# A decoder block on 8 cores: pairwise maximum read from PSUM, part of the pairwise minimum on GpSimd, and a new hand-written order

## The chip, the cores and the metric

The kernel runs on the eight cores of one Trainium2 chip. Each core takes four of the 32 sequences and runs the same program; no data goes between cores. The metric is the time of the slowest core in microseconds (us). The engines of a core are named as in the profile: PE (TensorE), DVE (VectorE), ACT (ScalarE), POOL (GpSimd) and SP (SyncE, here the queue of most DMAs).

## The reference

One decoder layer over x and ctx, both 32 x 128 tokens x 128 channels: a gated linear mixer with a post-norm, a sparse cross attention of 16 heads (8 channels each) with a post-norm, and a quantised feed-forward layer with a post-norm.

```python
H, E = (N_HEADS, D_K)
Q = (queries @ Wq + bq).reshape(B, L, H, E).transpose(0, 2, 1, 3)
K = (keys @ Wk + bk).reshape(B, L, H, E).transpose(0, 2, 1, 3)
V = (values @ Wv + bv).reshape(B, L, H, E).transpose(0, 2, 1, 3)
scores = jnp.einsum('bhqe,bhke->bhqk', Q, K) / jnp.sqrt(jnp.asarray(E, (scores_dtype := Q.dtype)))
if L > 32:
    top_k = max(16, L // 4)
    top_vals, top_idx = jax.lax.top_k(scores, top_k)
    sparse = jnp.full_like(scores, -jnp.inf)
    bi = jnp.arange(B)[:, None, None, None]
    hi = jnp.arange(H)[None, :, None, None]
    qi = jnp.arange(L)[None, None, :, None]
    scores = sparse.at[bi, hi, qi, top_idx].set(top_vals)
A = jax.nn.softmax(scores, axis=-1)
context = jnp.einsum('bhqk,bhke->bhqe', A, V)
context = context.transpose(0, 2, 1, 3).reshape(B, L, H * E)
return context @ Wo + bo
...
x = _layernorm(x + _L0_attn_ref(x, L0_attn_norm_scale, L0_attn_conv_w, L0_attn_conv_b, L0_attn_in_proj_w, L0_attn_dt_bias, L0_attn_head_mix, L0_attn_out_proj_w), axis=-1)
x = _layernorm(x + _L0_xattn_ref(x, ctx_1024, ctx_1024, L0_xattn_Wq, L0_xattn_bq, L0_xattn_Wk, L0_xattn_bk, L0_xattn_Wv, L0_xattn_bv, L0_xattn_Wo, L0_xattn_bo), axis=-1)
x = _layernorm(x + _L0_ffn_ref(x, L0_ffn_w1, L0_ffn_b1, L0_ffn_w2, L0_ffn_b2), axis=-1)
return x
```

Of each row of 128 scores the softmax keeps the 32 largest (`k`); the change touches how these are found. A core has 4 sequences x 16 heads x 128 such rows.

## The kernel before

A core's attention is cut into 32 units (`UNITS`), each two heads of one sequence: 128 queries x 256 scores. A unit goes through these steps:

- `scores` (PE) makes 128 x 256 scores in the PSUM bank `ps_scores`; always in its first 256 columns. `scores_copy` (ACT) copies them into one of 8 slots of `sc_sb`. `scores(u)` waits for the copy of unit u-1, since it writes the same columns.
- `highs` and `lows` (DVE, helper `halves`, L906) work on a batch of two units (`BATCH = 2`; batches 1, 2-3, 4-5, ..., 30): one 128 x 256 operation makes the larger of each pair (column i, column i+64), one makes the smaller. Both go into `split`, the highs in its first 64 columns of a head, the lows in the other 64.
- `top` (DVE, L873 and L893) has four rounds for each unit, each giving 8 of the 32 largest of each head: a MAX8 and, in all rounds but the last, a MATCH_REPLACE8 (with its MATCH_VALUE_LOAD) that strikes out what was found. Rounds 0 and 1 look at the 64 highs alone, rounds 2 and 3 at highs and lows, 128 columns. The 16 largest highs are sure to be among a row's 32 largest, so that `lows` are not needed before round 2. `top.9` in the order is unit 2, round 1.
- `gaps` and `falls` (POOL, L792, L802) subtract the 32nd and the first value from the 256 scores. From the gaps PE and ACT make the mask: `turn_gaps` (PE, transposes), `signs` (ACT, sign and its square), `rank` (PE), `barred` (ACT). `weigh` and `bar_rest` (PE) add falls and mask in `ps_probsT`, `exps` (ACT) takes the exponential, `times_v` (PE) multiplies with V.

Around these 32 units lie the mixer of sequence 0 (before the first unit), the mixers of sequence 1 and of 2-3 (between units, spread over all engines) and the output stages of three groups of sequences, the last of which follows the last unit.

The order is one hand-planned list, `ORDER`, of steps such as `highs.8` or `top.40`. Each engine walks the same list and carries out the steps that are its own, in that order; there is no other scheduling. Semaphores (`scores_copied`, `highs_made`, `lows_made`, `topk_done`, ...) hold an instruction until its input is there, and whatever stands behind it on its engine waits too. `warm.n` and `idle.n` are PE steps without use for the result: `WARM[n]` or `IDLE[n]` matmuls of 128 x 256 bf16 on a constant tile (`half`), to keep TensorE active. Before, there are 69 of the first kind (30 of them after all other work) and 56 of the second. `q_copy` (ACT) makes four copies, one per 32 partitions, in a row.

Of the kernel before, what the change touches and what calls it, by code (L numbers as in the profile page):

```python
# [95 lines left out]
def head_masks():  # L96
# [23 lines left out]
    q_copy.0 clip_xn.2 top.2 scores.1 conv.2 top.3 scores_copy.1 gaps.0 conv_sigmoid.1 highs.1 lows.1 scores.2 top.4  # L120
    silu.1 conv_exp.2 falls.1 top.5 project_dt.1 project_values.1 scores_copy.2 top.6 dt_exp.1 scores.3 v_copy.1
    dt_cap.1 project_kv.1 softplus.1 top.7 rope.1 scores_copy.3 cum.1 k_copy_low.1 scores.4 highs.2 project_gate.1
    lows.2 turn_gaps.0 scores_copy.4 cap_cum.1 top.8 signs.0 decay.1 top.9 vin.1 gate_exp.1 decays.1 conv_cap.2
# [1859 lines left out]
```

## Time and profile before

| what | value |
|---|---|
| time, median of 3 runs | 135.59 us (134.73 to 135.96) |
| profiled execution, slowest core (core 1) | span 130.4 us |
| the other cores' spans | 129.3 to 129.9 us |
| time outside the span (median less span) | about 5.2 us |
| first unit's scores (first round of `top`) | about 17 us into the span |
| last `top` instruction | about 118 us |

The span is what the profile's instructions cover on the slowest core. A profiled instruction has a start and a duration; neighbours on one engine can overlap at their ends, so that the distance from one start to the next is less than the duration. "Idle" ahead of an instruction is put down to what released it.

### The profile page before, as it was taken

Reading aid. Unit: us, or ns where it says so; the run is one execution under the profiler, and the core shown is the slowest. Engines: PE = TensorE matmul, PEld = TensorE weight load, DVE = VectorE, ACT = ScalarE, POOL = GpSimd, SP = SyncE. Lnnn points to the kernel's source line nnn. Section 1 sums busy time; section 2 is a strip of 40 time slices with the busy share of each in tenths; the row PEclk is TensorE's granted clock in tenths of the full one; section 3 lists DMA queues with packets and bytes.
Section 4 is the critical chain, followed back from the end, with each engine's and each line's share of the span. In section 5 each row is a group of like instructions: output and inputs, shape, how many; then the busy total and the mean of one; then the engine's idle time right before and its main releaser. Section 6 shows DMA issues by size and latency. Waiting matters only on the chain.

```text
span 130.4 us, 3314 instructions; the slowest of 8 cores (129.3 to 130.4 us)
## 1 busy us (share of the span) xinstructions
PE 115.2 (88%) x793; PEld 90.0 (69%) x793; DVE 115.5 (89%) x735; ACT 107.2 (82%) x350; POOL 77.4 (59%) x177
## 2 busy tenths in 40 slices
PE   5799988965788889798989999998989998797999
PEld 3477756744677568585778878686668966685777
DVE  5447578999999999999999999999999999999542
ACT  3267998997998999979988797989879999997641
POOL 7853464677759798775388824465765765741010
DMA  2892000000000000000000000000000000010001
GB/s 66 175 281 88 3 3 3 5 0 0 0 3 5 0 0 3 0 3 0 0 5 0 0 3 8 3 0 0 3 5 0 0 0 3 3 45 0 0 0 40
DMA packets 3068, 2.45 MB, mean 19 GB/s; under 512 B 229, under 2 KB 2794, under 8 KB 3050
## 3 DMA queue, kind: packets, MB, share of 16 engines
q1 hardware_dynamic: 2906, 2.18, 6.4%
q8 instruction: 6, 0.10, 0.3%
q14 instruction: 12, 0.10, 0.2%
q10 hardware_dynamic: 144, 0.07, 0.2%
HBM read 1.99 MB, written 0.26 MB: 17 GB/s over the span
## 4 chain that ended last, share of the span: by engine, by line
DVE 24%; PE 21%; issue 18%; ACT 18%; POOL 13%; DMA 4%; SPq 1%; POOLq 0%; ACTq 0%; DVEq 0%
DVE top L873 10%; DVE split L893 9%; POOL gap L792 4%; POOL fall L802 4%; PE ps_rank L1514 4%; DMA wts<-in_weights 4%; DVE split L906 4%; ACT barredT L1363 3%; PE ps_probsT L1514 3%; PE ps_scores L1514 3%; PE ps_b L1514 3%; PE ps_d L1514 2%; PE ps_rank L1746 2%; PE ps_ctx L1514 2%; ACT prT L1380 2%
## 5 line engine op out<-in xcount | busy, mean ns | idle before, releaser
L873 DVE MAX8 top<-split 128x8 f32<-128x64 f32 (+1 forms) x240 | 47.5, 245 | 0.1
L893 DVE MATCH_REPLACE8 split<-top,split 128x64 f32<-128x64 f32 (+1 forms) x180 | 40.2, 231 | 0.0
L792 POOL TENSOR_TENSOR gap<-sc_sb,top 128x256 f32<-128x256 f32 x31 | 21.0, 679 | 13.0 <-DVE top L873 12.9
L1514 PE MATMUL ps_scores<-kmaskT,qT 128*128 128x256 f32 x62 | 19.8, 401 | 2.0 <-ACT sc_sb L1103 1.1
L802 POOL TENSOR_TENSOR fall<-sc_sb,top 128x256 f32<-128x256 f32 x31 | 19.3, 632 | 1.7 <-PE ps_probsT L1514 1.4
L1514 PE MATMUL ps_probsT<-ident_sb,fall 128*128 128x128 f32 x124 | 19.8, 282 | 0.2
L1514 PEld LDWEIGHTS ps_probsT<-ident_sb,fall 128*128 128x128 f32 x124 | 16.3, 191 | 1.3 <-issue 0.9
L1746 PE MATMUL ps_rank<-ident_sb,gap 128*128 128x128 f32 x62 | 12.4, 282 | 4.7 <-ACT barredT L1363 3.5
L1514 PEld LDWEIGHTS ps_ctx<-vaug,prT 128*128 128x128 f32 x120 | 15.5, 191 | 0.4
L1363 ACT ACTIVATE barredT<-ps_rank,cst 128x256 bf16<-128x256 f32 x31 | 14.6, 472 | 1.2 <-PE ps_rank L1514 1.0
L1514 PE MATMUL ps_ctx<-vaug,prT 128*128 128x9 f32 x120 | 15.0, 243 | 0.0
L1354 ACT ACTIVATE signT<-ps_rank 128x256 bf16<-128x256 f32 x31 | 12.0, 386 | 3.1 <-PE ps_rank L1746 3.1
L906 DVE TENSOR_TENSOR split<-sc_sb 128x256 f32<-128x256 f32 (+1 forms) x32 | 13.7, 454 | 0.6 <-ACT sc_sb L1103 0.6
L893 DVE MATCH_VALUE_LOAD split<-top,split 128x8 f32 x180 | 14.3, 79 | 0.0
L1356 ACT ACTIVATE nonzeroT<-signT 128x256 bf16<-128x256 bf16 x31 | 12.9, 417 | 1.0
L1380 ACT ACTIVATE prT<-ps_probsT 128x256 f32<-128x256 f32 x31 | 11.6, 374 | 1.5 <-PE ps_probsT L1514 1.5
L1746 PEld LDWEIGHTS ps_rank<-ident_sb,gap 128*128 128x128 f32 x62 | 7.0, 142 | 8.3 <-issue 3.6
L1514 PEld LDWEIGHTS ps_scores<-kmaskT,qT 128*128 128x128 f32 x62 | 9.6, 190 | 4.0 <-issue 2.6
L1103 ACT ACTIVATE sc_sb<-ps_scores 128x256 f32<-128x256 f32 x31 | 11.8, 381 | 0.6 <-PE ps_scores L1514 0.2
L1514 PE MATMUL ps_ctx<-half 128*128 128x256 bf16 x56 | 9.6, 273 | 0.0
L1514 PE MATMUL ps_rank<-nonzeroT,by_nonzero 128*128 128x256 bf16 x31 | 8.6, 278 | 1.1 <-ACT nonzeroT L1356 1.0
L1514 PE MATMUL ps_rank<-signT,by_sign 128*128 128x256 bf16 x31 | 8.5, 275 | 0.6 <-ACT signT L1354 0.6
(339 smaller groups left out, 248.3 us busy)
## 6 DMA issues: line engine op xcount, KB each, us to landing
w_sb<-in_w SPq DMA_DIRECT2D x2, 256.0 KB
wts<-in_weights SPq DMA_DIRECT2D x2, 192.0 KB, 5.2
win_sb<-in_in_proj_w SPq DMA_DIRECT2D x1, 256.0 KB, 4.7
cst<-in_late SPq DMA_DIRECT2D x1, 204.5 KB, 5.3
x_sb<-in_x SPq DMA_DIRECT2D x1, 192.0 KB, 6.2
ctx_sb<-in_ctx SPq DMA_DIRECT2D x1, 192.0 KB, 6.6
out<-out_sb SPq DMA_DIRECT2D x1, 128.0 KB, 1.9
out<-out_sb SPq DMA_DIRECT2D x2, 64.0 KB, 1.6
```

The costliest lines, as they stand in the source:

```text
L792: g_.tensor_tensor(gap[:, u % MARKS, :, :], sc_sb[:, s, :, :], top[:, s, :, TOPK - 1:TOPK].broadcast_to([P, HG, S]), ALU.subtract)\
L802: g_.tensor_tensor(fall[:, u % MARKS, :, :], sc_sb[:, s, :, :], top[:, s, :, 0:1].broadcast_to([P, HG, S]), ALU.subtract)\
L873: ins = v.max(top[:, s, j, 8 * r:8 * r + 8], left(j))
L893: ins = v.match_replace(after(j), top[:, s, j, 8 * r:8 * r + 8], left(j), TAKEN)
L906: v.tensor_tensor(split[:, p:p + n, :, at], sc_sb[:, s:s + n, :, 0:HALF], sc_sb[:, s:s + n, :, HALF:S], op).then_inc(q[made], 1)
L1103: return a.activation(out_, in_, ACT.Identity, bias=bias, scale=scale)
L1354: a.activation(signT[:, n, :], ps_rank[:, GAP_AT], ACT.Sign).then_inc(q["signs_made"], 1)
L1356: a.activation(nonzeroT[:, n, :], signT[:, n, :], ACT.Square).then_inc(q["nonzero_made"], 1)
L1363: a.activation(barredT[:, u % MARKS, :], ps_rank[:, RANK_AT], ACT.Relu, bias=rank_from)\
L1380: ins = a.activation(out_, in_, ACT.Exp, scale=SCALE)
L1514: return t.matmul(out_, lhsT, rhs, start=start, stop=stop)
L1746: ins = t.transpose(ps_rank[:, token(j)], gap[:, u % MARKS, j, :], ident)
```

## The change

`lows` of seven batches (1, 3, 5, ..., 13: units 2-3, 6-7, ..., 26-27) go to POOL, as two operations on 32-bit integers: the two halves added as bit patterns into `both`, then the high subtracted as bit pattern, which leaves the bit pattern of the other value. The first waits for the scores' copy alone, the second for `highs`. The other nine `lows` stay on DVE.

`highs`, and the `lows` that stay, now take their first half from PSUM (`ps_scores`) and the second from `sc_sb`. The two units of a batch lie side by side in the bank, so `scores` of a batch's second unit waits for the copy of the first, and `scores` of a batch's first unit waits for `highs` (and `lows` on DVE) of the batch before. Highs have a tile of their own, `high`; the first MATCH_REPLACE8 reads it and writes `split`.

The filling matmuls are 31 `warm` (17 at the start, none behind the last real matmul) and 73 `idle`. The four copies of `q_copy` are four steps (`q_first` to `q_fourth`). `signs_made` counts both of the sign's steps. `ORDER` is a new list throughout.

```diff
+BY_BITS = (1, 3, 5, 7, 9, 11, 13,)
-WARM = (8, 1, 2, 2, 3, 3, 7, 5, 3, 2, 3, 18, 3, 9,)
-TAIL_FROM = 10
-IDLE = (2,) * 28
+WARM = (17, 6, 1, 3, 4,)
+TAIL_FROM = 5
+IDLE = (4, 4, 4, 4, 4, 3, 4, 4, 4, 4, 4, 4, 2, 4, 3, 3, 1, 1, 4, 4, 4,)
...
+        high, both = sb("high", [P, PAIRED, HG, HALF]), sb("both", [P, PAIRED, HG, HALF])
...
+        def scores_at(u):
+
+            return slice(HG * S * (u % BATCH), HG * S * (u % BATCH + 1))
...
+            def lows(u):
+
+                if not by_bits(u):
+                    return
+                which = batch(u)
+                s, p, n = u % SLOTS, u % PAIRED, len(which)
+                g_.wait_ge(q["scores_copied"], which[-1])
+                wait(g_, q["low_bits_made"], lows_at(u)[1] - 1)
+                st.done(g_.tensor_tensor(bits(both[:, p:p + n, :, :]), bits(sc_sb[:, s:s + n, :, 0:HALF]),
+                                         bits(sc_sb[:, s:s + n, :, HALF:S]), ALU.add))
+                st.wait()
+                g_.wait_ge(q["highs_made"], u // BATCH + 1)
+                g_.tensor_tensor(bits(split[:, p:p + n, :, HALF:S]), bits(both[:, p:p + n, :, :]),
+                                 bits(high[:, p:p + n, :, :]), ALU.subtract).then_inc(q["low_bits_made"], 1)
...
-            def halves(u, op, at, made):
+            def halves(u, op, out_, made):
...
-                s, p, n = u % SLOTS, u % PAIRED, len(which)
-                v.tensor_tensor(split[:, p:p + n, :, at], sc_sb[:, s:s + n, :, 0:HALF], sc_sb[:, s:s + n, :, HALF:S],
-                                op).then_inc(q[made], 1)
+                s, n = u % SLOTS, len(which)
+                left = ps_scores[:, HG * S * (u % BATCH):HG * S * (u % BATCH + n)].rearrange(
+                    "p (u j s) -> p u j s", j=HG, s=S)
+                v.tensor_tensor(out_, left[:, :, :, 0:HALF], sc_sb[:, s:s + n, :, HALF:S], op).then_inc(q[made], 1)
...
-                copy(sc_sb[:, u % SLOTS, :, :], ps_scores[:, 0:HG * S].rearrange("p (j s) -> p j s", j=HG))\
+                copy(sc_sb[:, u % SLOTS, :, :], ps_scores[:, scores_at(u)].rearrange("p (j s) -> p j s", j=HG))\
...
+                if split_in_two(u) and u % BATCH == 1:
+
+                    wait(t, q["scores_copied"], u - 1)
                 else:
-                    t.wait_ge(q["scores_copied"], u - 1)
-                mm(ps_scores[:, 0:HG * S], qT[:, b, quadrant, :],
+
+                    t.wait_ge(q["highs_made"], (u + 1) // BATCH)
+                    wait(t, q["lows_made"], lows_read(u))
+                mm(ps_scores[:, scores_at(u)], qT[:, b, quadrant, :],
```

The list itself tells a reader little; three places of the resulting instruction order are shown.

DVE before, from `highs` of units 8-9 to `highs` and `lows` of units 10-11 (L906 is the pairwise operation, the last row holds two of them; L873 is MAX8, L893 is MATCH_REPLACE8, L975 the mixer's scan):

```order
L975 SCALAR_TENSOR_TENSOR cdr<-keepc,cc 128x7 [waits mixer_other_cc_ready]
L906 TENSOR_TENSOR split<-sc_sb 128x4x64 [waits topk_done,scores_copied]
L873 MAX top<-split 128x8 [waits highs_made]
L873 MAX top<-split 128x8
L893 MATCH_REPLACE split<-top,split 128x64 [waits dve_steps]
L893 MATCH_REPLACE split<-top,split 128x64 [waits top8_ready]
L873 MAX top<-split 128x8 [waits dve_steps] x4
L873 MAX top<-split 128x8 [waits highs_made]
L873 MAX top<-split 128x8
L893 MATCH_REPLACE split<-top,split 128x64 [waits dve_steps]
L893 MATCH_REPLACE split<-top,split 128x64 [waits top8_ready]
L906 TENSOR_TENSOR split<-sc_sb 128x4x64 [waits topk_done,scores_copied] x2
```

DVE after, from `lows` and `highs` of units 8-9 to `highs` of units 10-11 (L948 is the pairwise operation; L913, L933 and L1019 are the same three as above):

```order
L948 TENSOR_TENSOR split<-ps_scores,sc_sb 128x4x64 [waits topk_done,scores_copied]
L948 TENSOR_TENSOR high<-ps_scores,sc_sb 128x256 [waits topk_done,scores_copied]
L913 MAX top<-split 128x8 [waits dve_steps,low_bits_made]
L913 MAX top<-split 128x8 [waits dve_steps]
L933 MATCH_REPLACE split<-top,split 128x128 [waits dve_steps] x2
L913 MAX top<-high 128x8 [waits highs_made]
L913 MAX top<-high 128x8
L933 MATCH_REPLACE split<-top,high 128x64 [waits dve_steps]
L933 MATCH_REPLACE split<-top,high 128x64 [waits top8_ready]
L913 MAX top<-split 128x8 [waits dve_steps] x4
L1019 SCALAR_TENSOR_TENSOR cdr<-keepc,cc 128x7 [waits mixer_other_cc_ready]
L948 TENSOR_TENSOR high<-ps_scores,sc_sb 128x256 [waits topk_done,scores_copied]
```

Between the two batches DVE had the `lows`, two rounds of 64 columns and two bare MAX8 rounds; now it has a round of 128 columns, one of 64, the two bare MAX8 rounds and a short scan, and the `lows` of units 10-11 are gone from this queue.

PE before, from `scores` of unit 10 to `scores` of unit 12 (each 128x256 matmul row on `ps_scores` is one unit; `ps_rank` and `ps_probsT` belong to earlier units):

```order
L1514 MATMUL ps_scores<-kmaskT,qT 128x256 [waits scores_copied,mixer_q_ready]
L1746 MATMUL ps_rank<-ident_sb,gap 128x128 [waits barred_made,gaps_made]
L1746 MATMUL ps_rank<-ident_sb,gap 128x128
L1514 MATMUL ps_ctx<-half 128x256 x2
L1514 MATMUL ps_probsT<-ident_sb,fall 128x128 [waits probsT_copied,falls_made]
L1514 MATMUL ps_probsT<-ident_sb,fall 128x128
L1514 MATMUL ps_scores<-kmaskT,qT 128x256 [waits scores_copied]
L1514 MATMUL ps_probsT<-barredT,bar 128x256 [waits barred_made]
L1514 MATMUL ps_rank<-signT,by_sign 128x256 [waits signs_made]
L1514 MATMUL ps_rank<-nonzeroT,by_nonzero 128x256 [waits nonzero_made]
L1514 MATMUL ps_scores<-kmaskT,qT 128x256 [waits scores_copied,mixer_q_ready]
```

PE after, around `scores` of units 10 and 11:

```order
L1559 MATMUL ps_rank<-signT,by_sign 128x256 [waits signs_made]
L1559 MATMUL ps_rank<-nonzeroT,by_nonzero 128x256 [waits signs_made]
L1559 MATMUL ps_scores<-kmaskT,qT 128x256 [waits lows_made,highs_made,mixer_q_ready]
L1796 MATMUL ps_rank<-ident_sb,gap 128x128 [waits barred_made,gaps_made]
L1796 MATMUL ps_rank<-ident_sb,gap 128x128
L1559 MATMUL ps_scores<-kmaskT,qT 128x256 [waits scores_copied]
L1559 MATMUL ps_probsT<-ident_sb,fall 128x128 [waits probsT_copied,falls_made]
L1559 MATMUL ps_probsT<-ident_sb,fall 128x128
```

The first of a pair now waits for DVE (`highs_made`, `lows_made`), where it waited for ACT's copy; all PE work behind it waits with it.

POOL before, around `gaps` of units 6 and 7 (L792) and the mixer of sequences 2-3:

```order
L792 TENSOR_TENSOR gap<-sc_sb,top 128x256 [waits gaps_turned,topk_done]
L531 TENSOR_TENSOR ra<-v_sb,cst 128x256 [waits mixer_v_copied,late_loaded]
L533 TENSOR_TENSOR rb<-vw_sb,cst 128x256
L536 TENSOR_TENSOR vrot<-ra,rb 128x256 [waits pool_steps]
L548 TENSOR_TENSOR vin<-vrot,dt_ 128x256 [waits mixer_dt_ready,pool_steps]
L792 TENSOR_TENSOR gap<-sc_sb,top 128x256 [waits gaps_turned,topk_done]
L802 TENSOR_TENSOR fall<-sc_sb,top 128x256 [waits probsT_ready,top8_ready]
```

POOL after, the same place, with the two integer operations for the `lows` of units 10-11 (L835, L839; `gaps` are L813, `falls` L823):

```order
L813 TENSOR_TENSOR gap<-sc_sb,top 128x256 [waits gaps_turned,topk_done]
L835 TENSOR_TENSOR both<-sc_sb 128x256 [waits low_bits_made,scores_copied]
L839 TENSOR_TENSOR split<-both,high 128x4x64 [waits highs_made,pool_steps]
L823 TENSOR_TENSOR fall<-sc_sb,top 128x256 [waits probsT_ready,top8_ready]
L552 TENSOR_TENSOR ra<-v_sb,cst 128x256 [waits mixer_v_copied,late_loaded]
L554 TENSOR_TENSOR rb<-vw_sb,cst 128x256
L557 TENSOR_TENSOR vrot<-ra,rb 128x256 [waits pool_steps]
L569 TENSOR_TENSOR vin<-vrot,dt_ 128x256 [waits mixer_dt_ready,pool_steps]
```

The two new rows stand between `gaps` of unit 7 and `falls` of unit 6, and the mixer's four operations (ra to vin) come behind them.

## Rows read from the trace of the kernel before

**Rows 1.** Page, part 1: busy us, share of the span, instructions

```profile
PE 115.2 (88%) x793; PEld 90.0 (69%) x793; DVE 115.5 (89%) x735; ACT 107.2 (82%) x350; POOL 77.4 (59%) x177
```

**Rows 2.** Windows: busy us (instructions) of PE, PEld, DVE, ACT, POOL; granted clock, DMA

```profile
40.00:50.00 10.00, 8.68 (x55) 6.54 (x54) 9.82 (x59) 9.46 (x29) 8.97 (x15) 1.00 0.01 2
...
100.00:110.00 10.00, 9.54 (x75) 7.50 (x74) 10.00 (x71) 9.53 (x34) 6.91 (x13) 1.00 0.00 1
```

**Rows 3.** DVE timeline, unit 1: start us, us, engine, line, operation, shapes, count

```profile
22.04 0.34 DVE L873 MAX8 top<-split 128x8 f32<-128x64 f32 x2
...
22.69 0.34 DVE L873 MAX8 top<-split 128x8 f32<-128x64 f32 x2
...
23.34 0.48 DVE L873 MAX8 top<-split 128x8 f32<-128x128 f32 x2
...
24.25 0.48 DVE L873 MAX8 top<-split 128x8 f32<-128x128 f32 x2
```

**Rows 4.** The pairwise operation, L906: its group by shape (xcount | busy, mean ns)

```profile
L906 DVE TENSOR_TENSOR split<-sc_sb 128x256 f32<-128x256 f32 x28 | 12.7, 475 | 0.2 <-ACT sc_sb L1103 0.2
```

**Rows 5.** L906 by its line: duration ns min/median/max

```profile
L906 DVE TENSOR_TENSOR split<-sc_sb x32: 274/414/945, 21.5 to 112.5; 128x256 f32<-128x256 f32 x28, 128x128 f32<-128x128 f32 x4
```

**Rows 6.** Timeline, one L906 alone, then two beside a POOL operation

```profile
29.17 0.42 DVE L906 TENSOR_TENSOR split<-sc_sb 128x256 f32<-128x256 f32 x1
29.50 0.42 DVE L975 TENSOR_TENSOR_SCAN fin<-shrink,vin 128x128 f32<-128x128 f32 x1
...
47.62 1.33 DVE L906 TENSOR_TENSOR split<-sc_sb 128x256 f32<-128x256 f32 x2 [0.17 <-ACT sc_sb L1103]
...
47.75 0.91 POOL L533 TENSOR_TENSOR rb<-vw_sb,cst 128x256 f32<-128x256 f32 x1
```

**Rows 7.** DVE timeline: TENSOR_TENSOR from SBUF and from PSUM; TENSOR_SCALAR from both

```profile
8.76 0.29 DVE L522 TENSOR_TENSOR xc<-z,zs 128x128 f32<-128x128 f32 x1 [0.72 <-ACT zs L1111]
...
10.79 0.29 DVE L948 TENSOR_TENSOR ra<-ps_b,cst 128x128 f32<-128x128 f32 x1 [0.23 <-PE ps_b L1514]
...
120.22 0.40 DVE L1023 TENSOR_SCALAR x<-ps_b,nmean,rs 128x128 f32<-128x128 f32 x1
...
120.66 0.23 DVE L1030 TENSOR_SCALAR q<-x 128x128 f32<-128x128 f32 x1
```

**Rows 8.** POOL by shape: 256-column operations with two inputs, count, busy, mean ns

```profile
L792 POOL TENSOR_TENSOR gap<-sc_sb,top 128x256 f32<-128x256 f32 x31 | 21.0, 679 | 13.0 <-DVE top L873 12.9
...
L536 POOL TENSOR_TENSOR vrot<-ra,rb 128x256 f32<-128x256 f32 x1 | 0.8, 789 | 0.1
```

**Rows 9.** Timeline: scores on PE, then their copy on ACT

```profile
25.11 0.67 PE L1514 MATMUL ps_scores<-kmaskT,qT 128*128 128x256 f32 x2 [0.20 <-ACT sc_sb L1103]
...
25.82 0.38 ACT L1103 ACTIVATE sc_sb<-ps_scores 128x256 f32<-128x256 f32 x1
...
47.82 1.04 ACT L1103 ACTIVATE kmaskT<-ps_e,bkmask,vec 128x256 f32<-128x256 f32 x2
```

**Rows 10.** Timeline of the start: PE, then the DVE instructions that waited

```profile
9.11 0.80 PE L1514 MATMUL ps_rank<-xc,win_sb 128*128 128x128 f32 x2
...
15.61 0.49 PE L1514 MATMUL ps_b<-wts,y 128*128 128x128 f32 x2
...
17.34 0.61 DVE L968 SCALAR_TENSOR_TENSOR sc_sb<-ps_scores,rs,bias_scores 128x128 f32<-128x128 f32 x2 [0.69 <-ACT rs L1136]
...
21.52 0.59 DVE L906 TENSOR_TENSOR split<-sc_sb 128x128 f32<-128x128 f32 x2 [0.46 <-ACT sc_sb L1103]
```

**Rows 11.** Timeline of the end

```profile
119.73 0.38 ACT L1380 ACTIVATE prT<-ps_probsT 128x256 f32<-128x256 f32 x1 [0.38 <-PE ps_probsT L1514]
119.82 0.48 DVE L1058 TENSOR_SCALAR pr<-masked,last_rden 128x128 f32<-128x128 f32 x2
...
126.70 3.44 PE L1514 MATMUL ps_rank<-half 128*128 128x256 bf16 x30
...
128.01 0.41 DVE L1011 TENSOR_SCALAR out_sb<-ps_d,mv,rs 128x128 f32<-128x128 f32 x1 [0.30 <-ACT rs L1136]
```

More of the change, by code:

```diff
@@ L120 @@
[L120 to L123, printed above, removed]
-    mixer_residual.1 top.12 k_copy_high.1 scores.5 gate_cap.1 weigh.0 top.10 gaps.1 scores_copy.5 conv_sigmoid.2
@@ new lines @@
+    scores_copy.6 v_attn_copy.1 exps.0 signs.1 scores.3 turn_gaps.0 project_gate.1 weigh.0 scores.4 project_kv.1
+    mixer_residual.1 scores.5 rank.0 idle.1 idle.2 scores.6 bar_rest.0 idle.3 turn_gaps.1 idle.4 mix.1 scores.7
+    ctx_turn.2 weigh.1 rank.1 project_dt.2 conv_cap.2 gate_cap.1 chunk_decay.1 lows.2 highs.4 lows.4 state.1 top.16
+    mx_copy.1 scores_copy.7 ctxT_copy.2 barred.1 dt_exp.2 mixer_sum.1 signs.2 mixer_spread.1 exps.1 mixer_rstd.1
+    top.20 carry_cum.1 top.10 top.13 top.14 gaps.1 seed.1 carry.1 falls.1 falls.2 silu.2 gated.1 gaps.2 top.11
@@ new lines @@
+    mixer_sum.2 project_out.2 top.43 top.53 falls.9 gated.2 gaps.10 setup_wo.0 turn_gaps.10 weigh.9 bar_rest.9
+    times_v.8 rank.10 fold.0 times_v.9 turn_gaps.11 signs.10 mixer_spread.2 top.47 top.49 highs.14 top.56 top.60
+    mixer_mean.2 gaps.11 lows.14 mixer_offset.2 exps.9 mixer_rstd.2 barred.10 x1.2 top.61 top.50 top.51 top.57
+    signs.11 x1T_copy.2 top.54 idle.9 x1_turn.2 weigh.10 bar_rest.10 rank.11 project_q.2 turn_gaps.12 scores.16
+    fold_copy.0 barred.11 q_first.2 top.58 falls.10 falls.11 gaps.12 quantise_w2.0 falls.12 gaps.13 normalise.0
@@ new lines @@
+    top.93 top.83 barred.19 x2.0 scores_copy.25 signs.20 top.86 top.89 top.87 top.90 highs.24 lows.24 exps.19
+    barred.20 clip_x2.0 gaps.21 falls.21 falls.22 gaps.22 gaps.23 falls.23 clip_hidden.0 falls.24 gaps.24 lows.26
+    gaps.25 gaps.26 top.94 top.91 top.96 top.100 x2_round.0 signs.21 exps.20 barred.21 scores_copy.26 xqT_copy.0
+    signs.22 scores_copy.27 exps.21 top.101 top.95 top.97 highs.26 scores.27 weigh.21 bar_rest.21 rank.22 hidden.0
+    ffn_residual.0 turn_gaps.23 weigh.22 bar_rest.22 scores.28 barred.22 h_round.0 top.104 top.98 top.99 top.108
@@ new lines @@
+    signs.26 out_spread.0 barred.26 exps.25 out_rstd.0 signs.27 exps.26 scores_copy.30 barred.27 out.0 signs.28
+    exps.27 barred.28 oT_copy.1 signs.29 top.112 top.110 top.111 lows.28 top.116 top.113 top.114 top.115 top.117
+    top.118 top.119 highs.30 lows.30 idle.15 turn_gaps.27 weigh.26 bar_rest.26 rank.27 times_v.25 times_v.26
+    turn_gaps.28 weigh.27 bar_rest.27 attn_residual.1 rank.28 top.120 top.121 top.122 top.123 top.124 neg_max.30
+    falls.29 falls.30 gaps.30 attn_mean.1 neg_max.31 idle.16 times_v.27 idle.17 turn_gaps.29 scores.31 weigh.28
@@ L187 @@
+    h_round.1 clip_x2.2 clip_hidden.2 hidden.1 ffn_residual.1 idle.20 xq_turn.2 xqT_copy.2 relu.1 out_rstd.1 hidden.2
+    ffn_residual.2 ffn_out.1 out_sum.1 ffn_out.2 out_rstd.2 out_sum.2 out.1 out.2
     """.split())]
@@ L817, in _ @@
                      "quantise_bias": quantise_bias, "residual": residual, "neg_max": neg_max,
[L818 removed]
+                     "setup_marks": setup_marks, "normalise": normalise, "lows": lows}
             def run(step, n):
```

176 lines of the change are left out of this document (87 added, 89 removed).

## The prediction, made before the changed kernel was run

> **What bounds the kernel now.** I read the page's busy shares first. DVE is busy for 115.5 us of the 130.4 us span and ACT for 107.2; PE's 115.2 contain filling matmuls, and POOL has 53 us free [rows 1]. Then the windows: between 40 and 50 us DVE is busy for 9.82 of 10 us, between 100 and 110 for all 10, while ACT stands at 9.5 and POOL at 9.0 and 6.9 [rows 2]. From the first scores at 17.3 us to the last softmax rows at 119.8 DVE has next to no idle time; the one clear hole is 0.46 us ahead of the first pairwise operation at 21.5 [rows 10, 11]. So the span is a start of 17.3 us, some 102 us of DVE work, and an end of 10.6 us. Work taken from DVE in the middle shortens the span one for one, as long as the others keep up.
>
> The timeline gives DVE's prices by the distance of starts: a round over 64 columns 0.65 us (22.04 to 22.69), one over 128 columns 0.91 (23.34 to 24.25), a bare last round 0.48 at most [rows 3]. A pairwise operation alone lasts 0.42 and holds DVE for 0.33 (29.17 to 29.50) [rows 6]. The 28 wide ones have a mean of 475 ns [rows 4] but a median of 414 and a maximum of 945 [rows 5]; the long ones run beside POOL operations with two inputs, as the two that take 1.33 us together at 47.6, when a POOL operation takes 0.91 [rows 6].
>
> **The change, part by part.**
>
> Seven `lows` leave DVE: 7 x 0.33 = 2.3 us.
>
> One input from PSUM takes away the delay beside POOL. The excess over the median is 28 x (0.475 - 0.414) = 1.7 us, part of it on the operations that leave anyway; it all goes. The row shows a DVE operation with two SBUF inputs and a POOL one both drawn out [rows 6]. The Trainium skill (SBUF — State Buffer, Who interferes with whom) says that an operation with two SBUF inputs and GpSimd's reads exclude each other, and one with at most one SBUF input never meets them; the trace agrees with its first half, its second half no row here shows.
>
> The price of reading PSUM: two-input operations of 128 columns take 0.29 us with one input from PSUM and 0.29 with both from SBUF [rows 7], so the nearest rows say nothing. The farthest, one-input operations, say 0.40 against 0.23 [rows 7]; for 25 remaining operations that would be 25 x 0.17 = 4.3 us. I take 0, since the form is that of the first pair; the other end goes into the range in part. The Trainium skill (VectorE: DVE Perf Modes, the section on the TRN2 errata) gives 120 fixed cycles from PSUM against 58 from SBUF. By it the 25 would cost 25 x 62 cycles / 0.96 GHz = 1.6 us (an estimate from that page), and the sum below would be 128.1 instead of 126.5.
>
> POOL gets 14 operations of 256 columns. Integer ones are not in the trace; two-input ones of that width take 0.68 to 0.79 us on average [rows 8], so 9.5 to 11 us; at twice that, 22. It fits into 53 us of idle time [rows 1], but between 40 and 50 us POOL has only 1.0 left [rows 2] and there the order puts a pair (units 10-11), with `falls` and the mixer's `ra` to `vin` behind it. DVE needs lows only at round 2. Counting the new DVE list with the prices above, the shortest stretch from `highs` to that round is batch 22: four rounds of 64 columns, one of 128 and two bare ones, 4.4 us; the pair needs 1.4 to 1.6. So late lows cost nothing unless POOL is 3 us behind; then DVE would stand.
>
> The new wait: `scores` of a batch's first unit waits for `highs`. Behind it in PE's queue stand `turn_gaps`, `rank` and `bar_rest` of earlier units, for which ACT waits with signs, masks and exponentials. From one `highs` to the next there is now a fixed chain: scores 0.67, copy 0.38, scores 0.67, copy 0.38 [rows 9], and four handovers of 0.04 to 0.1 us: 2.3 to 2.5 us. DVE's own work between two `highs` hides it if it is longer. Counted in the new list it is over 4 us at eleven of fifteen places, but short at four: from the batch of unit 1 to that of unit 2 (2 x 0.65 + 0.91 = 2.2), from unit 2 to 4 (about 2.9), 8 to 10 (0.91 + 0.65 + 2 x 0.48 and a short scan, 2.7) and 16 to 18 (3.1). In the third, two wide key copies (1.04 us [rows 9]) stand between the two score copies on ACT, in the fourth a pair for signs. I take 0.2 to 0.3 us at each, 0.9 in all; the bounds are 0 and 15 x 0.4.
>
> The start: the wait of 0.46 at 21.5 goes, since `q_first` alone stands ahead of the scores' copy with one other step, where four copies stood [rows 10]. A projection of two passes takes 0.80 us at 9.1 and 0.49 at 15.6 [rows 10], so at 9.1 TensorE still runs at the lower of its two levels (1.2 and 2.4 GHz), though the windows print a granted clock of 1.00 [rows 2]. There are 17 filling matmuls at the very start now, where there were 8. If the rate rises before 9.1, the chain to the first scores gains 0.3 at the projection and as much in the one behind it; fewer fillers ahead of real work and two ACT steps out of the way give another 0.2. I take 0.5, of 0 to 0.8.
>
> The end: 30 fillers after the last real matmul go. They ended at 130.14 (126.70 + 3.44), but the last store starts after 128.42 (128.01 + 0.41) and needs its time too [rows 11], so it covers them: 0. What hid both was each other; if the store is longer than it was, nothing changes either. The one risk is that eleven fillers between the last stages become four. The last unit's DVE work and the exponentials of the unit before end within 0.2 us of each other (120.30 and 120.11 [rows 11]), and both move with DVE.
>
> Copies of q in four steps, one semaphore less: 0, they are on ACT, which has 23 us free [rows 1].
>
> Sum: 2.3 + 1.7 + 0.46 + 0.5 - 0.9 = 4.1, cut to 3.9, as the whole ACT work now has to fit into less time. Span 130.4 - 3.9 = 126.5 us. The median of the runs lies 5.2 above the profiled span (135.59 - 130.4), so 131.7 us.
>
> **Rivals.** (a) Reading PSUM costs, or the delay beside POOL stays: 1.6 to 1.7 us less, 133.4 us. For it: no row shows a wide operation with a PSUM input; against it: the pair of 0.29. Chance 0.11. The page on the errata says so by its figures.
> (b) POOL falls behind, integer operations being slow: at 1.4 us each the 40 to 60 us stretch is over-full by some 4 us, of which DVE feels half through the mixer's scans: 133.7 us. Against it: 4.4 us of room at the tightest lows. Chance 0.08.
> (c) The end runs at TensorE's lower rate: PE's part of the last chain, taken as a fifth of its 10.6 us, doubles: 133.8 us. For it: fewer fillers; against it: real matmuls come in every stretch of 1 us there. Chance 0.05.
> (d) Slower or no gain: the chain through PE and ACT is not hidden. ACT is busy for 9.5 of 10 us [rows 2], so each of the four steps can wait for its turn. The gain of 5.0 without stalls is used up at 5.0 / 15 = 0.33 us for each handing over, and the time is over 1% longer from (5.0 + 1.4) / 15 = 0.43 us on: 137 us there. In between lies 134.5 to 136. For it: before, ACT's copies could run up to seven units ahead and now at most one batch; against it: eleven of fifteen places have 1.5 us and more to spare. Chance 0.12, half of it within 1%.
> (e) More: no stalls, 0.8 at the start: 5.3, and the earlier POOL operations, themselves less delayed, bring another 0.5: 129.8. Chance 0.06.
>
> **How the numbers follow.** My forecast, 130.3 to 133.0 us, has a chance of 0.58 and stands at 131.7. About 1% (1.4 us) is what a measurement of this kernel can tell from no change, so faster means below 134.2. Forecast and (e), most of (a) and two thirds of (b) and (c) lie there: 0.58 + 0.06 + 0.10 + 0.05 + 0.03 = 0.82. Same: the rest of (a) to (c) and half of (d), 0.11. Slower: 0.07. The range 129.8 to 134.4 leaves out (d) and the far ends of (a) to (c).
>
> **What would show it.** DVE's pairwise operations are 25, with a mean near 0.42 and none over 0.5 us; if their mean is 0.48, (a) is right. POOL's integer operations take 0.6 to 0.8 us, and DVE never waits for POOL at a round 2. DVE's idle time ahead of pairwise operations, put down to the scores' copy on ACT, is 1 us in sum, at batches 4, 10 and 18; 5 us would be (d). First scores at about 16.8 us instead of 17.3. From the last softmax rows to the end 10.6 us as before; more would be (c). The forecast is wrong if DVE is busy for clearly less than all of the middle.

## The result and the profile after

| | kernel before | changed kernel |
|---|---|---|
| time, median of 4 runs each, on one chip | 135.68 us (134.73 to 135.96) | 129.93 us (129.74 to 130.21) |
| ratio of the times, 95% interval | | 0.961 (0.957 to 0.966) |
| profiled execution: slowest span, others | 130.4; 129.3 to 129.9 us | 128.1; 126.8 to 127.6 us |
| median core: first scores on DVE | 16.39 us | 16.35 us |
| median core: first scores to end of the last MAX8 | 101.14 us | 99.13 us |
| median core: from there to the end | 11.94 us | 11.81 us |

The change gains 5.7 us, 131.7 had been forecast. The two profiled executions show only 2.3 us of it (130.4 - 128.1). In every execution for which time and spans are both known, the time is the slowest core's span and 1.7 to 2.0 us. So the profiled execution of the kernel before was one of 132.1 to 132.4 us, and the executions at 135.7 must have had a slowest core near 133.9. The experiments find that core.

The page of the changed kernel, part 1, answers to [rows 1]:

```profile
PE 112.5 (88%) x772; PEld 86.3 (67%) x772; DVE 112.1 (88%) x728; ACT 106.4 (83%) x350; POOL 83.6 (65%) x191
```

DVE does 3.4 us less, POOL 6.2 more. Two windows answer to [rows 2] (the same columns):

```profile
40.00:50.00 10.00, 8.95 (x61) 6.90 (x59) 10.00 (x69) 9.56 (x28) 8.90 (x17) 1.00 0.01 2
...
100.00:110.00 10.00, 9.68 (x82) 7.95 (x81) 9.74 (x69) 9.69 (x35) 6.40 (x13) 1.00 0.00 1
```

DVE is still the engine that sets the middle. The start (timeline of PE, then of DVE) answers to [rows 10]:

```profile
1.05 3.47 PE L1559 MATMUL ps_d<-half 128*128 128x256 bf16 x17 [1.05 <-POOL half L641]
...
8.85 0.49 PE L1559 MATMUL ps_rank<-xc,win_sb 128*128 128x128 f32 x2
...
12.54 0.70 PE L1559 MATMUL ps_scores<-kw,wts 128*128 128x256 f32 x2 [1.06 <-ACT kw L1147]
```

```profile
17.16 0.61 DVE L1012 SCALAR_TENSOR_TENSOR sc_sb<-ps_scores,rs,bias_scores 128x128 f32<-128x128 f32 x2 [0.60 <-ACT rs L1180]
```

The projection does take 0.49 instead of 0.80 us, but PE then waits 1.06 us for `kw` on this core (0.36 us or less on the other seven), and the first scores are no earlier on the median core. The groups by shape on DVE and POOL (count | busy, mean ns | idle before) answer to [rows 4, 8]:

```profile
L948 DVE TENSOR_TENSOR high<-ps_scores,sc_sb 128x256 f32<-128x256 f32 x14 | 5.8, 414 | 0.7 <-ACT sc_sb L1147 0.7
L948 DVE TENSOR_TENSOR split<-ps_scores,sc_sb 128x256 f32<-128x256 f32 x7 | 2.9, 409 | 0.0
...
L813 POOL TENSOR_TENSOR gap<-sc_sb,top 128x256 f32<-128x256 f32 x31 | 19.7, 638 | 9.1 <-DVE top L913 7.5 <-PE ps_probsT L1559 1.5
...
L835 POOL TENSOR_TENSOR both<-sc_sb 128x256 int32<-128x256 int32 x7 | 5.1, 726 | 0.0
L839 POOL TENSOR_TENSOR split<-both,high 128x256 int32<-128x256 int32 x7 | 5.1, 725 | 0.5
```

No wide pairwise operation is drawn out any more, and PSUM costs nothing: 409 and 414 ns, where the median before was 414 [rows 5]. DVE's timeline shows what came instead:

```profile
24.34 0.42 DVE L948 TENSOR_TENSOR high<-ps_scores,sc_sb 128x256 f32<-128x256 f32 x1 [0.75 <-ACT sc_sb L1147]
...
34.34 0.41 DVE L948 TENSOR_TENSOR high<-ps_scores,sc_sb 128x256 f32<-128x256 f32 x1
34.79 0.35 DVE L913 MAX8 top<-high 128x8 f32<-128x64 f32 x2
...
38.67 0.49 DVE L913 MAX8 top<-split 128x8 f32<-128x128 f32 x2 [0.28 <-DVE split L933]
...
53.18 1.08 DVE L1019 TENSOR_TENSOR_SCAN fin<-shrink,vin 128x256 f32<-128x256 f32 x1
...
55.45 0.17 DVE L1019 TENSOR_TENSOR_SCAN carr<-fade,seeds 128x8 f32<-128x8 f32 x1 [0.54 <-POOL seeds L602]
...
57.17 0.49 DVE L913 MAX8 top<-split 128x8 f32<-128x128 f32 x2 [0.26 <-DVE split L933]
...
106.86 0.49 DVE L913 MAX8 top<-split 128x8 f32<-128x128 f32 x2 [0.26 <-DVE split L933]
```

and POOL's second operation for the lows of units 10-11:

```profile
48.26 0.72 POOL L839 TENSOR_TENSOR split<-both,high 128x256 int32<-128x256 int32 x1
```

One wait for the scores' copy (24.34). Five times a MAX8 follows directly on the `high` that it reads, and starts 0.45 us after it (34.34 to 34.79), where `lows` used to follow after 0.33. Three times (38.67, 57.17, 106.86) DVE stands idle for 0.26 to 0.28 us ahead of a round 2; the text calls them the three stands. They are at the rounds of units 5, 10 and 28 by the order of `top`, and none of them waits for POOL: the lows of units 5 and 28 are DVE's own, and POOL had finished those of unit 10 at 48.98. And once a scan waits for POOL's `seeds`.

### The profile page after: what moved, and what is told of

It reads as the page before. It is cut to its first block, busy times and chain, and to the rows that moved or that the text cites. A ratio compares the mean times of both kernels' runs of the same rounds, so it can differ in the third digit from the quotient of the medians.

```text
span 128.1 us, 3290 instructions; the slowest of 8 cores (126.8 to 128.1 us)
## 1 busy us (share of the span) xinstructions
PE 112.5 (88%) x772; PEld 86.3 (67%) x772; DVE 112.1 (88%) x728; ACT 106.4 (83%) x350; POOL 83.6 (65%) x191
## 4 chain that ended last, share of the span: by engine, by line
PE 35%; POOL 17%; ACT 17%; issue 11%; DVE 11%; DMA 6%; SPq 2%; POOLq 0%; ACTq 0%; DVEq 0%
PE ps_scores L1559 7%; PE ps_ctx L1559 6%; DMA x_sb<-in_x 6%; PE ps_probsT L1559 5%; POOL gap L813 5%; PE ps_rank L1796 4%; PE ps_rank L1559 3%; PE ps_b L1559 3%; DVE top L913 3%; ACT barredT L1407 3%; DVE split L933 3%; ACT signT L1398 2%; POOL fall L823 2%; ACT sc_sb L1147 2%; PE ps_d L1559 2%
## 5 line engine op out<-in xcount | busy, mean ns | idle before, releaser
L913 DVE MAX8 top<-split 128x8 f32<-128x128 f32 (+1 forms) x180 | 37.2, 257 | 0.8 <-DVE split L933 0.8
L933 DVE MATCH_REPLACE8 split<-top,split 128x64 f32<-128x64 f32 (+1 forms) x120 | 28.2, 242 | 0.0
L813 POOL TENSOR_TENSOR gap<-sc_sb,top 128x256 f32<-128x256 f32 x31 | 19.7, 638 | 9.1 <-DVE top L913 7.5
L1559 PE MATMUL ps_scores<-kmaskT,qT 128*128 128x256 f32 x62 | 20.3, 409 | 1.6 <-ACT sc_sb L1147 0.8
L823 POOL TENSOR_TENSOR fall<-sc_sb,top 128x256 f32<-128x256 f32 x31 | 18.9, 616 | 3.3 <-PE ps_probsT L1559 2.9
L1559 PE MATMUL ps_ctx<-vaug,prT 128*128 128x9 f32 x120 | 15.5, 246 | 0.0
L933 DVE MATCH_REPLACE8 split<-top,high 128x64 f32<-128x64 f32 x60 | 12.1, 209 | 0.0
L1559 PE MATMUL ps_ctx<-half 128*128 128x256 bf16 x73 | 11.1, 273 | 0.0
L913 DVE MAX8 top<-high 128x8 f32<-128x64 f32 x60 | 10.3, 213 | 0.2
L933 DVE MATCH_VALUE_LOAD split<-top,split 128x8 f32 x120 | 9.5, 79 | 0.0
```

The costliest lines, as they stand in the source:

```text
L813: g_.tensor_tensor(gap[:, u % MARKS, :, :], sc_sb[:, s, :, :], top[:, s, :, TOPK - 1:TOPK].broadcast_to([P, HG, S]), ALU.subtract)\
L823: g_.tensor_tensor(fall[:, u % MARKS, :, :], sc_sb[:, s, :, :], top[:, s, :, 0:1].broadcast_to([P, HG, S]), ALU.subtract)\
L913: ins = v.max(top[:, s, j, 8 * r:8 * r + 8], left(j))
L933: ins = v.match_replace(after(j), top[:, s, j, 8 * r:8 * r + 8], left(j), TAKEN)
L1559: return t.matmul(out_, lhsT, rhs, start=start, stop=stop)
```

## The experiments

In many executions of the kernel before one core or more starts late (shown under e1). So the ratios below are to those of its executions in which none does, and the times measured beside a run are told where they matter.

**The fillers at the end (e1, e2).**

```diff
-WARM = (8, 1, 2, 2, 3, 3, 7, 5, 3, 2, 3, 18, 3, 9,)
+WARM = (8, 1, 2, 2, 3, 3, 7, 5, 3, 2, 3, 0, 0, 0,)
```

> The kernel before without the 30 filling matmuls behind the last real one. The change took 5.7 us from the time but 2.3 us from the profiled span of the slowest core (130.4 to 128.1), so some 3.4 us went outside of what the two profiles show. Theory A: the fillers cost it. In timed executions of the kernel before they run at the lower rate or after the stores, and without them its time is about 132.3 us. Theory B, as predicted (the last store covers them): within 0.3 us of 135.7, and the 3.4 us belong to something else, such as the clock of the middle.

Measured: 135.55 us (135.50 to 135.59), no faster than the kernel before (median 135.17 beside it); ratio 1.029 (1.026 to 1.031), since each of its four executions has a late core. e2 gives the changed kernel 30 fillers at its very end.

> The changed kernel with 30 filling matmuls added behind its last real one. Theory A: it loses what the other run gains, about 133.3 us instead of 129.9. Theory B (the store covers them): 129.9 to 130.2 us.

Measured: 130.04 us (129.41 to 130.92). Theory B holds in both runs: the fillers behind the last real matmul cost nothing. But e1's cores are worth a look (span, mean granted clock; then PE's timeline on core 6 and on core 0):

```profile
core 0: 129.4 us, clock 0.996
...
core 6: 133.9 us, clock 1.000
```

```profile
7.03 0.79 PE L1514 MATMUL ps_scores<-center,wts 128*128 128x128 f32 x2 [0.77 <-DMA wts<-in_weights]
...
9.75 1.06 PE L1514 MATMUL ps_b<-xc,win_sb 128*128 128x128 f32 x4
...
17.38 1.06 PE L1514 MATMUL ps_scores<-kw,xT 128*128 128x256 f32 x2
...
18.77 0.49 PE L1514 MATMUL ps_d<-half 128*128 128x256 bf16 x3
```

```profile
6.51 0.80 PE L1514 MATMUL ps_scores<-center,wts 128*128 128x128 f32 x2 [0.34 <-DMA wts<-in_weights]
...
9.15 0.61 PE L1514 MATMUL ps_b<-xc,win_sb 128*128 128x128 f32 x4
...
13.33 0.67 PE L1514 MATMUL ps_scores<-kw,xT 128*128 128x256 f32 x2
```

Four `ps_b` matmuls take 1.06 us on core 6 and 0.61 on core 0. On core 6 TensorE keeps to the cadence of its lower level (1.2 GHz) until 18.7 us, on core 0 until 9.0 (the expectation of e5 below says 8.2), while the granted clock is printed as 1.00 for both. The same matmuls come 4 us later (17.38 for 13.33), the first scores at 20.85 us for 16.34, and from there to the last MAX8 both cores need the same 101.1 us. Over 52 executions of the kernel before beside the experiments, 33 have such a core (span 132.6 or more; 58 of 416 cores) and take 134.4 to 136.0 us; the 19 without one take 131.7 to 133.0, median 132.04. The median without a late core is 3.6 us below the 135.68 of the result: that is the missing time. One trace shows such a core from inside; the others are known by their spans.

**The start (e5, e6).** e5 is the kernel before with `WARM[0]` = 17 for 8, e6 the changed kernel with 8 for 17.

> The kernel before with 17 instead of 8 filler matmuls at its start, and nothing else. In the profiled run of e1_before_no_tail seven cores have spans of 129.3 to 130.4 us and one, core 6, has 133.9; on core 6 TensorE runs its matmuls at the cadence of 1.2 GHz until about 18.8 us, on core 0 until 8.2 us. Theory S (the start): the longer unbroken row of fillers lifts TensorE to 2.4 GHz on every core by 5 us, so that no core comes late, and the slowest span falls from 132.7 to 133.9 to that of the other cores, 130.0 to 130.5: a time of 131.8 to 132.3 us in every run, against a median of 135.2 for the kernel before. Rival O (the late core has another cause, or the fillers come too early to matter): still one core at 132.7 to 133.9 in most runs, median about 135.2. Rival D (nine fillers more delay the transposes of x behind them by 0.9 us, and all behind): 132.7 to 133.2 in every run.

Measured: 132.27 us (131.90 to 132.48) in ten executions, the kernel before beside it 134.76 median of 20; ratio 0.998 (0.995 to 1.001). Not one of 80 cores is late. PE on core 6 of e5:

```profile
1.05 3.58 PE L1514 MATMUL ps_d<-half 128*128 128x256 bf16 x17 [1.05 <-POOL half L620]
4.46 0.39 PE L1514 MATMUL ps_c<-ident,x_sb 128*128 128x128 f32 x2
...
6.56 0.49 PE L1514 MATMUL ps_scores<-center,wts 128*128 128x128 f32 x2 [0.95 <-DMA wts<-in_weights]
...
8.71 0.49 PE L1514 MATMUL ps_rank<-xc,win_sb 128*128 128x128 f32 x2 [0.38 <-DVE xc L522]
```

On this core PE is at 2.4 GHz at its first real matmul (0.39 us, 0.77 in e1), and a pause of 0.95 us for the weights no longer matters. The level rises at 4.2 to 6.7 us on the eight cores of e5, at 6.8 to 12.0 on those of the kernel before. Theory S holds for the kernel before. An ordinary core gains nothing by it: its first scores come at 16.74 us in e5, 16.39 before.

> The changed kernel with 8 instead of 17 filler matmuls at its start, and nothing else. Theory S: at least one core keeps TensorE at 1.2 GHz for up to 10 us longer in most runs and comes 1 to 4 us late; time 131.5 to 134 us, against 129.9 for the changed kernel. Rival O: what the start does for the changed kernel lies in its order of the first steps, not in the fillers: 129.7 to 130.2 us.

Measured: 130.57 us (130.39 to 132.01): no core late by the 3 us and more seen before in four executions, all of them about 0.7 us later than in the changed kernel (first scores 17.05 for 16.35), one core 2 us. S had promised 131.5 or more and falls for the changed kernel, where the fillers are worth 0.6 us; rival O (130.2 at most) falls too. Something else in the changed kernel seems to be a second guard against the late core, such as its order of the first steps or its other fillers. It is not an earlier rise of the level, which comes at 8.4 to 12.1 us on the eight cores of e6's trace. This was not taken apart, and four executions (32 cores) are few, though the kernel before had a late core in nearly two of three.

**Inputs of the pairwise operations (e3, e7).** The edit in both; e3 is on the changed kernel, e7 on e4 below.

```diff
-                left = ps_scores[:, HG * S * (u % BATCH):HG * S * (u % BATCH + n)].rearrange(
-                    "p (u j s) -> p u j s", j=HG, s=S)
+                left = sc_sb[:, s:s + n, :, :]
```

> The changed kernel with both inputs of the pairwise operations from SBUF; the waits and the order stay. Theory as predicted (port shared with POOL): the operations have a mean of 0.46 to 0.50 us again, 1 to 1.7 us in all, time 131.0 to 131.6. Rival: the new order keeps them apart from POOL's work or other waits take it up, time within 0.3 us of 129.9.

> e4_after_lows_dve (all lows on VectorE, right behind their highs) with both inputs of the pairwise operations taken from SBUF, as the kernel before took them, and nothing else; to be compared with e4's 128.97 us. Theory C (two SBUF inputs are slowed while GpSimd works): 28 operations start to start from 0.414 to 0.475 us and a few over 1 us, 1.7 us in sum, most of it kept: 130.3 to 130.9 us. Rival Q (with GpSimd's integer operations gone there is little to meet): 129.0 to 129.4 us. Rival P (more than the contention, as in e3_after_sbuf, which lost 2.8 us): 131.5 to 132.

Measured: e3 132.73 us (131.89 to 133.79), 2.8 above the changed kernel and more than either of its theories; e7 133.98 (133.78 to 134.18), 5.0 above e4. From first scores to last MAX8: 101.89 for 99.13, and 103.37 for 98.45. e7's groups on DVE:

```profile
L947 DVE TENSOR_TENSOR split<-sc_sb 128x256 f32<-128x256 f32 x14 | 8.8, 630 | 0.0
L947 DVE TENSOR_TENSOR high<-sc_sb 128x256 f32<-128x256 f32 x14 | 7.1, 506 | 0.3 <-ACT sc_sb L1146 0.3
```

and one of them in its timeline:

```profile
99.38 0.41 DVE L947 TENSOR_TENSOR high<-sc_sb 128x256 f32<-128x256 f32 x1
99.47 0.80 POOL L823 TENSOR_TENSOR fall<-sc_sb,top 128x256 f32<-128x256 f32 x1
99.72 0.83 DVE L947 TENSOR_TENSOR split<-sc_sb 128x256 f32<-128x256 f32 x1
```

From start to next start, all 32 pairwise operations take 14.9 us in e7 and 10.1 in e4: 4.8 of the 4.9 us. All theories of e7 fell, C by a factor of three. Its error was to take the delay of the old order (1.7 us) for the new one: there 6 operations hold DVE for more than 0.5 us, in e7 13. The new order puts them beside `falls` and `gaps`, and with both inputs from SBUF it is slower than the old one (103.37 for 101.14): it is only good because they read PSUM.

**Where the lows are made (e4, e10).**

```diff
-BY_BITS = (1, 3, 5, 7, 9, 11, 13,)
+BY_BITS = ()
...
-    ctx_turn.2 weigh.1 rank.1 project_dt.2 conv_cap.2 gate_cap.1 chunk_decay.1 lows.2 highs.4 lows.4 state.1 top.16
+    ctx_turn.2 weigh.1 rank.1 project_dt.2 conv_cap.2 gate_cap.1 chunk_decay.1  highs.4 lows.4 state.1 top.16
```

and each of the seven `lows` right behind its `highs`.

> The changed kernel with the seven lows back on DVE, right behind their highs, with one input from PSUM; nothing on POOL in their place. Predicted price 7 x 0.33 = 2.3 us more: 132.2. Rival: the profile after shows 0.449 us instead of 0.332 from the start of seven highs to the next instruction, a latency that lows would fill, so that the lows cost 7 x (0.33 - 0.12) = 1.5 us, and POOL's 9 us come back: 131.0 to 131.4.

Measured: 128.97 us (128.57 to 129.38), ratio 0.979 (0.972 to 0.985): a microsecond faster than e2's 130.04 on the same chip. Both theories expected a loss. DVE makes seven lows more (2.31 us) and yet needs 0.68 us less from first scores to last MAX8 (98.45 for 99.13). So the changed kernel loses 3.0 us elsewhere. Start to start against e4, 0.60 of them are at the five MAX8 directly behind `high`, 3 x 0.35 at the three stands ahead of a round 2, which e4 does not have, 0.54 at the wait for `seeds`, which POOL makes behind two `gaps`, and 0.6 at two scans `fin` (53.18 is one), drawn out while POOL works. That POOL's work draws the scans out is read from the two timelines and was not tried by itself.

> Lows on GpSimd for three batches only (units 14, 18, 22), where no wait of VectorE for GpSimd stands in the trace of the changed kernel; the other lows on VectorE right behind their highs, as in e4_after_lows_dve. Theory H (each handing over gives 0.33 us less 0.12 for the reader's wait, and what made the change's seven a loss are the waits at units 2 to 10 and 26): 3 x 0.21 = 0.6 us less than e4 between the first scores and the last top, 97.8 us instead of 98.4; time about 128.4 us. Rival G (GpSimd's integer operations cost VectorE as much everywhere, by later gaps, falls and copies): 98.4 us or more, 129.0 or more.

e10 leaves only the lows of units 14, 18 and 22 on GpSimd (`BY_BITS = (7, 9, 11,)`). Measured: 128.76 us (128.45 to 129.44); first scores to last MAX8 98.07, 0.38 less than e4 of the 0.6 expected. Handing over gains 0.13 us for each of these three; H holds with a smaller gain, G falls. Handing over the other four as well costs 1.06 us (98.07 to 99.13), as much as the three stands (3 x 0.35), which e10 does not have either.

**The reader behind `high` (e9, e11).** Five highs (three in e11) one round earlier:

```diff
-    top.65 highs.18 turn_gaps.14 scores.20 weigh.13 bar_rest.13 rank.14 top.72 top.76 top.66 top.70 top.67 top.77
+    highs.18 top.65  turn_gaps.14 scores.20 weigh.13 bar_rest.13 rank.14 top.72 top.76 top.66 top.70 top.67 top.77
```

> The changed kernel with five of its highs (units 6, 14, 18, 22, 26) one round earlier on VectorE, so that a round of another unit stands between the operation that writes high and the MAX8 that reads it; nothing else. In the changed kernel these five take 0.446 to 0.459 us from their start to that of the MAX8 behind them, the other eight with an operation between 0.315 to 0.341. Theory L (the reader waits 0.12 us for the write): 0.6 us less between the first scores and the last top, 98.5 us instead of 99.1, and about 129.3 us against 129.9. It also gives GpSimd the highs 0.7 us earlier, so that a wait for lows at a later round can shrink by as much: 129.0. Rival N (the 0.12 us is taken back at the next wait for GpSimd or for a copy): 99.1 us, 129.9.

> e10_after_three with the highs of the three batches one round earlier on VectorE. Theories H and L together: 0.36 us less than e10, 97.5 us between the first scores and the last top against 98.4 in e4 and 99.1 in the changed kernel; time about 128.0 us, the fastest so far. By rival N of e9 the same as e10; by rival G 129.0 or more.

Measured: e9 130.43 us (130.05 to 130.78), e11 129.15 (128.50 to 129.50); first scores to last MAX8 99.73 for 99.13, and 98.27 for 98.07. Theory L falls as a plan. The 0.12 us behind `high` does go (0.34 us from each to the next), but DVE now stands 0.10 to 0.29 us ahead of each of the five, and the MAX8 take 0.4 us more in sum. The wait moved, and grew. The three stands at 38.67, 57.17 and 106.86 are in e9 too. They are ahead of the 188th, 316th and 700th of DVE's 797 instructions in the trace, on all 48 cores of the six profiled executions with that program length (changed kernel, e2, e3, e6, e8, e9), each 0.26 to 0.28 us, whatever changed around them; e4 and e7 (810 instructions) and e10 to e12 (804) have no stand at these rounds. So they seem to go with the place in DVE's row of instructions and not with the work of POOL; their cause stays open.

**The fillers between (e8).** `IDLE` all 0 in the changed kernel, 73 matmuls less (the expectation says 72).

> The changed kernel without its 72 filler matmuls between 18 us and the end (the idle steps are empty); the fillers of the start stay. Theory B (VectorE sets the end, and the granted clock stays at 2.4 GHz without them): 129.5 to 130.1 us, no difference. Rival I (TensorE falls to 1.2 GHz in its pauses and then is late for VectorE): mean granted clock under 0.97 on several cores and 131 us or more.

Measured: 131.86 us (131.31 to 132.64), 1.9 above. Windows (busy of PE, PEld, DVE, ACT, POOL; granted clock) and DVE's waits on core 6:

```profile
20.00:30.00 10.00, 7.60 (x43) 5.76 (x41) 9.24 (x61) 9.39 (x32) 6.95 (x17) 0.97 0.01 2
30.00:40.00 10.00, 8.93 (x41) 6.93 (x41) 9.69 (x74) 7.35 (x26) 7.66 (x17) 0.69 0.00 1
40.00:50.00 10.00, 8.55 (x42) 6.35 (x42) 7.24 (x43) 8.41 (x25) 8.81 (x18) 0.83 0.00 0
```

```profile
44.15 0.42 DVE L948 TENSOR_TENSOR split<-ps_scores,sc_sb 128x256 f32<-128x256 f32 x1 [1.83 <-ACT sc_sb L1147]
48.51 0.43 DVE L948 TENSOR_TENSOR high<-ps_scores,sc_sb 128x256 f32<-128x256 f32 x1 [0.93 <-ACT sc_sb L1147]
```

PE has pauses where the fillers were (7.60 of ten us busy, 9.15 in the changed kernel), then the granted clock is 0.69 and 0.83, and the chain scores, copy, scores, copy no longer keeps up with DVE. Rival I holds, though one core stayed at 0.985 and had 127.3 us. Without fillers the change would be worth nothing against an execution of the kernel before that has no late core (132.04 us).

**The pause at the end (e12).** e10 with `WARM[5]` = 5, a step behind `xq_turn.2`.

> e10_after_three with five filler matmuls more, in the pause of TensorE ahead of the last hidden layer (120.7 to 121.4 us). In e10's profiled run core 6 has its last matmuls at 1.2 GHz from 121.3 us, behind this pause, and a span of 127.7 us, core 0 at 2.4 GHz and 126.1; over e10's four runs a core with such a late end (mean granted clock 0.975 to 0.977) sets the slowest span in three. Theory K (the pause lets the level fall on some cores): without it no core has a clock at or below 0.98 and the slowest span is 126.4 to 127.0 in every run, a time of 128.2 to 128.8 with a median of 128.4 us. Rival M (the level falls for what lies before the pause, or is not held by five matmuls): single cores at 127.5 or more remain, median 128.8. Rival R (the fillers delay the hidden layer): all cores 0.2 us or more later than in e10. Also shown: the fastest version of the study against both kernels.

In e10 PE's last matmuls on core 6, and on core 0:

```profile
121.35 0.57 PE L1559 MATMUL ps_scores<-xqT,w1T 128*128 128x128 bf16 x4 [0.46 <-ACT xqT L1147]
121.71 0.74 PE L1559 MATMUL ps_d<-x,ident 128*128 128x128 f32 x2
...
123.42 0.63 PE L1559 MATMUL ps_d<-w2T,hq 128*128 128x128 bf16 x4
```

```profile
120.66 0.40 PE L1559 MATMUL ps_scores<-xqT,w1T 128*128 128x128 bf16 x4 [0.46 <-ACT xqT L1147]
120.89 0.44 PE L1559 MATMUL ps_d<-x,ident 128*128 128x128 f32 x2
...
121.88 0.39 PE L1559 MATMUL ps_d<-w2T,hq 128*128 128x128 bf16 x4
```

Measured: 128.53 us (128.12 to 129.50) in six executions; first scores to last MAX8 98.06, as in e10. No core has a clock at or below 0.98 any more, but in two executions one or two cores still end at 127.6 to 127.8 us (clock 0.985 or 0.986). K holds in half: with five matmuls the fall comes later and on 3 of 48 cores, in e10 on 4 of 32. These are few, and e10's and e12's times overlap, so the gain in time is not shown. e12's slowest execution is below the fastest of the changed kernel (129.74), on another chip; its ratio to the kernel before without a late core is 0.974 (0.969 to 0.980).

## Why the prediction was right and wrong

The time of 129.93 lies in the range, near its lower end of 129.8, and the sign is right. But the forecast of 131.7 was 1.8 us too high, and that it came so near is in part luck: two errors pulled against each other. The sum promised 3.9 us from one execution's span; between executions without a late core the gain is 2.1 us (132.04 to 129.93, a ratio of 0.984), 1.8 less than promised. The other 3.6 us come from a core that the trace at hand didn't contain and no term stood for.

**The step that failed first: the start.** "I take 0.5, of 0 to 0.8", and with it "the median of the runs lies 5.2 above the profiled span". The working read the filler row rightly as something that lifts the level earlier, but priced it on one core of one execution, and one of the later ones (first scores at 17.34 us for a median of 16.39). After the change the slowest core has them at 17.16, not at 16.8. For the median core the change of the start is worth 0 (16.39 and 16.35); for the slowest of eight, which sets the time, it takes away a core that is 3 us and more late in 33 of 52 executions. In the kernel before the longer row alone does that (e5); in the changed kernel the row is worth 0.6 us and something else guards as well (e6), so that the 3.6 us can't be put down to the row alone. The 5.2 us between median and span was taken as a constant; it is 1.7 to 2.0, and the other 3.2 to 3.5 were the late core. The time of the profiled execution was not known, and the sum took the median for it.

**The middle** gained 2.0 us where 3.4 were forecast (the sum of 3.9 less the start's 0.5). Term by term, start to start on DVE:

| term | forecast | measured |
|---|---|---|
| seven lows leave DVE | -2.3 | -2.31 |
| delay of pairwise operations beside POOL | -1.7 | -1.96 (12.07 to 10.10 for 32 of them, e4) |
| price of reading PSUM | 0 | 0 (414 and 414 ns) |
| waits for scores and their copies | -0.46 + 0.9 | +0.12: one of 0.75, where two had 0.63 |
| MAX8 directly behind `high` | not seen | +0.60 |
| three stands ahead of a round 2, none for POOL's lows | 0 | +1.05 |
| scan waiting for `seeds` on POOL | 0 | +0.45 (0.54 for 0.09) |
| scans drawn out beside POOL | not seen | +0.16 |
| a MAX8 that had waited for DVE itself | not seen | -0.09 |
| sum | | -1.98 |

So the first three terms held. **The step that failed in the middle is the term of the stalls, "0.9 in all"**: it was over-sized where it was looked for and put at nothing where it came. On the chain through PE and ACT four places were priced at 0.9 us; one has 0.75, at the batch of unit 2, and the other three, batches 4, 10 and 18, have none (rival d did not come). The sentence "So late lows cost nothing unless POOL is 3 us behind" held as far as it goes: POOL's integer operations took 0.73 us, the 0.68 to 0.79 of the nearest rows, its lows were ready 0.3 to 9 us ahead of every round 2 that reads them, and rival (b) did not come. But it looked at that one meeting of the two engines alone. The lows had filled DVE's time behind `high` (+0.60), POOL's row now makes `seeds` later (+0.45), and three stands of DVE (+1.05) came whose cause is open. Against e4, which keeps the lows on DVE, the changed kernel pays 3.0 us for 2.31 saved, and a third of that is the stands.

**Rival (a)** fell on both counts. Reading PSUM costs nothing, and the delay beside POOL is gone: none of 25 pairwise operations lasts over 0.425 us, though POOL is busy for 8.90 of the ten us between 40 and 50. The Trainium skill (SBUF — State Buffer, Who interferes with whom) says that an operation with at most one SBUF input never meets GpSimd's reads; the runs agree. The Trainium skill (VectorE: DVE Perf Modes, TRN2 errata) gives 62 cycles more for a PSUM input, an estimate of 1.6 us here; the measurement differs, 0 ns for each, and decides.

**The end**: fillers behind the last real matmul cost nothing, as said (e1, e2). That it might run at the lower level (c) was given 0.05; it does so on single cores in part of the executions. In e10 such a core needs 12.8 us from its last MAX8 to the end, the others 11.9. The changed kernel has one by its clock (0.976 and 0.977) in two of its four executions, and there it is the slowest core; e1, which has no fillers behind the last matmul either, has no core below 0.992. So the fewer fillers ahead of the last stages seem to cost something, up to 0.9 us on one core, where the sum had 0; e12 tries it only in part.

## What to carry to other kernels

Time and span of several executions come first: where the median time is further above the profiled span than in a run that has both, look for a core that is late in the other executions, and read its start by the cadence of the matmuls, not by the printed clock. A row of fillers ahead of the first real work is worth what the unluckiest core loses, not what the profiled one does: 2.5 us in the kernel before, 0.6 in the changed one. Work moved to an idle engine saves its own time less what it had hidden and what the other engine now does later: three operations of 0.33 us gained 0.13 each (e10), seven lost (e4), so that they are hardly worth moving. And an order that lays two-input operations side by side on DVE and POOL needs one input in PSUM.
